# Decoder layer with two attentions and a quantised feed-forward part: normalising passes on ScalarE, softmax row sums by folds on GpSimd, and a new order of all engines

## The chip, the cores and the metric

The kernel runs on one core of one Trainium2 chip. The metric is the device time of one execution in microseconds; the kernel before has a median of 298.39 us over three runs (296.78 to 298.64). The core has five engines that run their own instruction streams and meet at semaphores: TensorE (PE, with its weight loads PEld), VectorE (DVE), ScalarE (ACT), GpSimd (POOL) and SyncE (SP), which here only issues DMA.

## What is computed

The input is x, 32 sequences of 64 tokens of 256 values, and a context of the same size. Float32 comes in and goes out. Cut to what matters:

```python
x = x + attn(layernorm(x))                  # 16 heads of 16, causal softmax(q k / 4), then Wo
x = x + xattn(layernorm(x), ctx, mask)      # q from x, k and v from ctx, scores clipped to +-50,
                                            # masked keys -50, softmax, Wo, times residual scale,
                                            # then a layernorm of its own with gamma and beta
x = x + ffn(layernorm(x))                   # rows quantised to 8 bits, weights to -1, 0, 1:
                                            # down(quant(silu(gate(q)) * up(q)))
layernorm(x) = (x - mean(x)) / sqrt(var(x) + 1e-5)
softmax(s)   = exp(s - max(s)) / sum(exp(s - max(s)))
```

## The kernel before

The 2048 rows are cut into 16 tiles of 128 rows (two sequences each), numbered n = 0 to 15. Each tile goes through first attention (names ending in A, or q1, k1, v1), second attention (B, q2, k2, v2), the layernorm of its output (D), and the feed-forward part (C, u, h, hs, down, fin). Nothing is looped: each step of a tile is a small function `do_step(n)`, and at the end of each engine's block stands a list, written out by hand, of all its calls for all 16 tiles. This list is the order of that engine, and an instruction that waits holds up everything behind it in its list. So tiles overlap only as far as the five lists let them. Most tiles of SBUF are rings of two (`ring(...)`), x1 has four copies, x2 three, xin six, ctx_sb three. PSUM has eight banks, and tables at the top of the file (XT_A, QK_1, SC_A, UP_0 and so on) say which bank each step of each tile uses. Because of the rings and the banks, PE's list also has explicit waits on other engines' semaphores between its calls.

What the change touches:

- A layernorm ahead of an attention: `do_statsA` (L999) and `do_mvA` (L1006) on DVE give mean and variance; `do_vepsA` (L289) and `do_rstdA` (L294) on POOL give 1/sqrt(var + eps); `do_xnA` (L1013) on DVE applies both in one pass over 128x256 values; PE turns the result and ACT copies it out of PSUM (`do_xnT_A`, L408). The second attention has the same steps with B, and `do_xnB` is L1064.
- Softmax of first attention: DVE takes the row maxima of the 16 heads in one pass over 128x1024 scores in PSUM (`do_negmax`, L1018) and subtracts them in two halves (`do_sub0` L1024, `do_sub1` L1028); ACT takes the exponentials in two halves (`do_expA0` L440, `do_expA1` L444); DVE sums each row of 64 in one pass over 128x1024 (`do_sumA`, L1033) and inverts 16 sums (`do_rsumA`, L1038); POOL multiplies in two halves (`do_probN0` L299, `do_probN1` L304); PE turns the halves.
- Second attention is not divided before its product with the values, and its own sums come out of the matmul, so there is no sumB.
- Feed-forward part of a tile on DVE: `do_u0`, `do_h0`, `do_u1`, `do_h1` and two maxima (`do_hmax0`, `do_hmax1`), each over 128x512, then five short ones (`do_hs1` to `do_hs4`, `do_hd`).
- Once per kernel, in the first 60 us, DVE sums the absolute weights of the feed-forward part in three passes (L981) and, with ACT, rounds and quantises them (L1239, L994, L995, L556, L560).
- `hold_clock(n, bank)` (L675) issues n small matmuls into a free bank whose result nobody reads. There are 278 of them: 64 at the start, 13 in between, 201 behind the last steps of second attention.

Of the kernel before, what the change touches and what calls it, by code (L numbers as in the profile page):

```python
# [10 lines left out]
ALU = mybir.AluOpType  # L11
# [35 lines left out]
XT_A = (0, 3, 1, 0, 0, 4, 1, 7, 0, 2, 0, 5, 4, 7, 7, 4)  # L47
QK_1 = (0, 3, 1, 0, 7, 4, 7, 2, 3, 1, 7, 6, 4, 7, 4, 0)
V_1 = (2, 1, 5, 2, 6, 5, 1, 1, 4, 3, 2, 5, 3, 0, 6, 6)
SC_A = tuple(score_set(*k) for k in ((4, 1), (2, 1), (1, 1), (1, 1), (0, 1), (2, 1), (4, 1), (4, 1), (4, 1), (3, 1), (3, 1), (0, 1), (2, 1), (0, 1), (1, 1), (3, 1)))  # L50
PT_0 = (5, 5, 1, 4, 1, 0, 0, 3, 0, 1, 6, 2, 1, 4, 3, 2)
PT_1 = (7, 0, 5, 7, 0, 2, 2, 0, 0, 2, 5, 7, 2, 7, 6, 6)
PV_A = (7, 0, 5, 6, 0, 2, 2, 0, 0, 0, 5, 7, 5, 7, 6, 6)
Y_A = (7, 0, 5, 0, 2, 2, 1, 5, 0, 4, 5, 2, 5, 7, 6, 6)
XT_B = (6, 3, 2, 1, 1, 0, 7, 7, 6, 0, 5, 4, 4, 6, 2, 0)
Q_2 = (6, 3, 4, 2, 1, 0, 7, 7, 7, 1, 3, 5, 5, 7, 2, 0)
K_2 = (1, 2, 5, 7, 7, 2, 5, 6, 3, 4, 6, 5, 1, 7, 5, 0)
V_2 = (4, 7, 1, 6, 2, 1, 6, 7, 1, 5, 5, 0, 7, 6, 7, 0)
SC_B = tuple(score_set(*k) for k in ((4, 1), (4, 1), (0, 1), (3, 1), (3, 1), (0, 1), (0, 1), (2, 1), (3, 1), (0, 1), (1, 1), (2, 1), (2, 1), (2, 1), (2, 1), (0, 1)))
PV_B = (1, 2, 4, 7, 4, 7, 6, 2, 2, 5, 5, 0, 1, 6, 2, 5)  # L60
OT_B = (0, 3, 4, 7, 5, 7, 6, 6, 2, 5, 5, 0, 1, 6, 2, 5)
Y_B = (0, 2, 4, 7, 5, 7, 6, 0, 5, 5, 5, 0, 7, 6, 2, 5)
XQT = (4, 2, 0, 6, 7, 7, 1, 4, 7, 1, 2, 0, 6, 4, 0, 1)
UP_0 = ((4, 5), (2, 0), (2, 3), (6, 0), (0, 1), (0, 6), (6, 7), (0, 1), (7, 1), (3, 4), (3, 4), (3, 4), (6, 5), (4, 5), (0, 7), (1, 0))
UP_1 = ((7, 6), (5, 6), (1, 0), (4, 1), (0, 1), (1, 2), (6, 7), (2, 3), (0, 2), (1, 5), (7, 1), (4, 7), (4, 7), (7, 0), (6, 4), (4, 6))
H_T = (7, 1, 4, 5, 7, 6, 5, 6, 2, 6, 5, 6, 6, 5, 0, 0)
DOWN = (7, 1, 4, 5, 7, 6, 7, 6, 7, 2, 5, 6, 6, 5, 0, 0)
W_SUM = 5
BV_T = 2
BV_Y = 6  # L70


def decoder_layer(nc, xs, ctxT, mask, wq1, wk1, wv1, wo1, wq2, wk2, wv2, wo2, vectors, wgu, wdn,
                  out):
    ctx = ExitStack()
    with ctx:
# [163 lines left out]
        def _(pool):  # L240
# [51 lines left out]
            def do_rstdA(n):  # L292
                pool.wait_ge(sems["vepsA"], n + 1)
                pool.tensor_tensor(rstdA(n)[:], vepsA(n)[:], nhalf[:], ALU.pow)\  # L294
                    .then_inc(sems["rstdA"], 1)
# [1077 lines left out]
```

## Time and profile before

| what | value |
|---|---|
| median of three runs | 298.39 us (296.78 to 298.64) |
| the profiled execution's own time | 297.6 us |
| span of the profile, first to last instruction | 295.7 us |
| PE busy, matmuls | 273.6 us (93%) |
| PEld busy, weight loads | 223.2 us (75%) |
| DVE busy | 258.8 us (88%) |
| ACT busy | 213.4 us (72%) |
| POOL busy | 125.7 us (43%) |
| mean granted TensorE clock | 0.994 |

The span leaves out 1.9 us of the profiled execution's time, which lie outside of its instructions. Busy time of PE is the union of pipelined matmuls, whose ends are modelled, so a high share does not mean that PE works at its peak; the hold_clock matmuls count in it too. The mean of an instruction includes a latency that overlaps with the next one on its engine; where instructions follow each other without a gap, the distance of their starts is shorter than their duration.

### The profile page before, as it was taken

To read this page: it belongs to the slowest core of one execution; us is meant where nothing else is said; L and a number is where in the kernel's file an instruction comes from. 1 tells how busy PE (TensorE), PEld (TensorE's weight loads), DVE (VectorE), ACT (ScalarE), POOL (GpSimd) and SP (SyncE) were. 2 spreads that over 40 slices of the span, in tenths; PEclk is the share of its full clock that TensorE was granted. 3 is DMA by queue.
4 is the path that set the end of the run, shared out by engine and by line. 5 is a ranking of instruction groups with operands and counts; after the bars stand their busy time and mean duration, and the time that the engine had idled before them with its cause. 6 is when DMAs were issued, how large, how long until landed. Compare 5 with 4: busy or idle time off the path is not lost.

```text
span 295.7 us, 9519 instructions
## 1 busy us (share of the span) xinstructions
PE 273.6 (93%) x3855; PEld 223.2 (75%) x3872; DVE 258.8 (88%) x696; ACT 213.4 (72%) x469; POOL 125.7 (43%) x215
## 2 busy tenths in 40 slices
PE   6988789999999999799999999899999999979785
PEld 6877577887888788597787788688787786567564
DVE  2569999999699799698998997898998999998991
ACT  2575569788678887786696889579786886655543
POOL 7222367466738225554343542532354624322100
PEclk9999999999999999999999999999999999979999
DMA  7980010001011001001000010000020000001001
GB/s 229 400 349 6 2 37 22 18 5 35 4 23 34 21 20 55 0 21 38 19 29 12 0 40 20 20 0 20 21 55 3 18 3 20 20 1 38 0 20 38
DMA packets 8683, 12.68 MB, mean 43 GB/s; under 512 B 1088, under 2 KB 7232, under 8 KB 8384
## 3 DMA queue, kind: packets, MB, share of 16 engines
q1 hardware_dynamic: 7344, 10.10, 10.3%
q10 hardware_dynamic: 1296, 1.98, 1.9%
q8 instruction: 31, 0.51, 0.7%
q14 instruction: 12, 0.10, 0.1%
HBM read 9.97 MB, written 2.10 MB: 41 GB/s over the span
## 4 chain that ended last, share of the span: by engine, by line
PE 39%; DVE 38%; ACT 10%; issue 5%; DMA 5%; ACTq 1%; POOL 1%; POOLq 0%; DVEq 0%
PE psum L617 12%; PE psum L623 8%; PE psum L629 5%; PE psum L671 3%; PE psum L645 3%; DMA ctx_sb<-in_ctxT 3%; DVE negmax L1018 3%; PE psum L663 3%; DVE wabs L981 2%; DVE hh L1163 2%; DMA xin<-in_xs 2%; DVE hh L1158 2%; DVE hh L1177 2%; DVE sumA L1033 2%; DVE x L1103 2%
## 5 line engine op out<-in xcount | busy, mean ns | idle before, releaser
L299 POOL TENSOR_TENSOR probN<-probA,rsumA 128x512 f32<-128x512 f32 x16 | 17.0, 1062 | 37.1 <-DVE rsumA L1038 37.1
L671 PE MATMUL psum<-wgu_q,xqT 128*128 128x512 bf16 x111 | 28.4, 379 | 3.5 <-issue 0.8
L536 ACT ACTIVATE hr<-hh,codedc,hsc 128x1024 f32<-128x1024 f32 x16 | 19.9, 1242 | 5.2 <-DVE hsc L1206 5.0
L1018 DVE TENSOR_REDUCE negmax<-psum 128x16 f32<-128x1024 f32 x16 | 19.4, 1215 | 3.8 <-PE psum L645 3.8
L677 PE MATMUL psum<-identb 128*128 128x128 bf16 x278 | 20.1, 239 | 2.5 <-POOL roundc L258 2.5
L327 POOL TENSOR_SCALAR probB<-expB,hi_all 128x1024 f32<-128x1024 f32 x16 | 18.1, 1128 | 10.1 <-ACT expB L509 10.0
L671 PEld LDWEIGHTS psum<-wgu_q,xqT 128*128 128x128 bf16 x128 | 11.5, 98 | 13.4 <-DVE hh L1177 0.9
L1033 DVE TENSOR_REDUCE sumA<-probA 128x16 f32<-128x1024 f32 x16 | 19.3, 1208 | 2.4 <-ACT probA L444 2.4
L677 PEld LDWEIGHTS psum<-identb 128*128 128x128 bf16 x278 | 19.1, 109 | 2.7 <-POOL roundc L258 2.4
L663 PEld LDWEIGHTS psum<-vB,probB 128*64 128x64 f32 x512 | 16.2, 138 | 6.5 <-DVE hh L1163 2.3
L332 POOL TENSOR_SCALAR vepsD<-mvD 128x1 f32<-128x1 f32 x16 | 5.8, 360 | 35.4 <-DVE mvD L1090 35.3
L663 PE MATMUL psum<-vB,probB 128*64 128x34 f32 x512 | 18.0, 225 | 2.5 <-DVE hh L1163 1.8
L541 ACT ACTIVATE hT<-psum 128x1024 bf16<-128x1024 int16 x16 | 16.4, 1023 | 4.9 <-PE psum L629 4.8
L322 POOL TENSOR_TENSOR x1b<-x,vectors_sb 128x256 f32<-128x256 f32 x16 | 11.8, 738 | 17.2 <-DVE x L1103 15.4
L629 PE MATMUL psum<-ident,probN 128*128 128x128 f32 x128 | 18.4, 277 | 0.5 <-ACT expB L509 0.5
L623 PE MATMUL psum<-xnTA,wq 128*128 128x128 f32 x128 | 17.6, 281 | 1.3 <-ACT xnTA L408 0.8
L623 PEld LDWEIGHTS psum<-xnTA,wq 128*128 128x128 f32 x128 | 15.8, 191 | 3.0 <-ACT xnTA L408 1.2
L509 ACT ACTIVATE expB<-psum 128x1024 f32<-128x1024 f32 x16 | 16.5, 1030 | 1.6 <-PE psum L645 1.4
L623 PE MATMUL psum<-ctx_sb,wk 128*128 128x128 f32 x128 | 17.3, 278 | 0.4 <-DMA ctx_sb<-in_ctxT 0.4
L617 PE MATMUL psum<-wdn_q,hT 128*128 128x256 bf16 x128 | 16.9, 275 | 0.8 <-ACT hT L541 0.8
L623 PE MATMUL psum<-xnTA,wk 128*128 128x128 f32 x128 | 17.6, 280 | 0.0
L623 PE MATMUL psum<-xnTB,wq 128*128 128x128 f32 x128 | 17.3, 278 | 0.0
(152 smaller groups left out, 842.5 us busy)
## 6 DMA issues: line engine op xcount, KB each, us to landing
xin<-in_xs SPq DMA_DIRECT2D x16, 128.0 KB, 2.9
wgu_f<-in_wgu SPq DMA_DIRECT2D x1, 2048.0 KB, 14.1
out<-fin SPq DMA_DIRECT2D x16, 128.0 KB, 1.7
ctx_sb<-in_ctxT SPq DMA_DIRECT2D x13, 128.0 KB, 2.2
wdn_f<-in_wdn SPq DMA_DIRECT2D x1, 1024.0 KB, 15.9
vectors_sb<-in_vectors ACTq DMA_DIRECT2D x1, 514.5 KB, 8.4
wv<-in_wv ACTq DMA_DIRECT2D x2, 256.0 KB, 5.5
wk<-in_wk SPq DMA_DIRECT2D x2, 256.0 KB, 5.0
```

What stands on the lines that cost most here:

```text
L299: pool.tensor_tensor(probN(n)[:, 0:8], exp_rows(n)[:, 0:8], rsumA(n)[:, 0:8].unsqueeze(2).broadcast_to([P, H // 2, S]), ALU.mult)\
L327: pool.tensor_scalar(probB(n)[:], expB(n)[:], hi_all[:, n:n + 1], E_LO, ALU.min, ALU.max)\
L509: act.activation(expB(n)[:], score_banks(SC_B[n]), ACT.Exp, scale=SCALE)\
L536: act.activation(hr(n)[:], hh(n)[:], ACT.Identity, bias=codedc[:], scale=hsc(n)[:, 2:3])\
L617: last = pe.matmul(dst, x[:, c, :], w[:, c, :], start=(c == 0), stop=(c == n - 1))
L623: last = pe.matmul(dst[:, o * P:(o + 1) * P], w[:, c, o * P:(o + 1) * P], x[:, c, :], start=(c == 0), stop=(c == CC - 1))
L629: last = pe.transpose(dst[:, c * P:(c + 1) * P], src[:, c * P:(c + 1) * P], idt[:])
L663: last = pe.matmul(bank(k)[h * S:(h + 1) * S, n * VW:(n + 1) * VW], prob[:, n % PC, (n // PC) * P + h * S:(n // PC) * P + (h + 1) * S], v[ ...
L671: last = pe.matmul(bank(k), x[:, c, :], wgu_q[:, c, f0:f0 + HALF], start=(c == 0), stop=(c == CC - 1))
L677: pe.matmul(bank(free, P), identb[:], identb[:], start=True, stop=True)
L1018: dve.tensor_reduce(negmax(n)[:].rearrange("p (r m) -> p r m", r=PC), score_rows(SC_A[n]), AX.X, ALU.max, negate=True)\
L1033: dve.tensor_reduce(sumA(n)[:], probA(n)[:].rearrange("p r (m k) -> p (r m) k", k=S), AX.X, ALU.add)\
```

## The change

1. `do_xnA` and `do_xnB` leave DVE. ACT does both passes, as an Identity activation with a scale and a bias per row: x times rstd plus shift. The shift, minus mean times rstd, is a new short instruction on POOL for each (`do_shiftA`, `do_shiftB`), between rstd and the pass.
2. The row sums of first attention: POOL adds the two halves of each row of 64 exponentials (`do_fold32_0`, `do_fold32_1`, eight heads each, 128x256 results), then the halves of the result (`do_fold16_0`, `do_fold16_1`, 128x128 results). DVE's `do_sumA` then sums rows of 16 instead of 64 (128x256 in place of 128x1024).
3. All five lists and the bank tables are new. Some waits become explicit where neighbours in a list could be relied on before; `do_x1` no longer waits on x1b, and `do_mvB` no longer on xnB. PE starts with v2(0) and k2(0) instead of xn_t_A(0). There are 175 hold_clock matmuls: 64 at the start, 25 and 19 in between, 67 behind the last steps of second attention. In DVE's list, the feed-forward passes of tile 13 now come before yD(15), the first DVE step behind the last output projection of second attention; before, they came behind it.

```diff
+            def do_shiftA(n):
+                pool.wait_ge(sems["rstdA"], n + 1)
+                pool.tensor_scalar(shiftA(n)[:], mvA(n)[:, 0:1], rstdA(n)[:], -1.0, ALU.mult, ALU.mult)\
+                    .then_inc(sems["shiftA"], 1)
...
+            def do_fold32_0(n):
+                pool.wait_ge(sems["expA0_done"], n + 1)
+                pool.tensor_tensor(fold32(n)[:, 0:8], exp_rows(n)[:, 0:8, 0:32], exp_rows(n)[:, 0:8, 32:64], ALU.add)\
+                    .then_inc(sems["fold32_0_done"], 1)
+
+            def do_fold16_0(n):
+                pool.wait_ge(sems["fold32_0_done"], n + 1)
+                pool.tensor_tensor(fold16(n)[:, 0:8], fold32(n)[:, 0:8, 0:16], fold32(n)[:, 0:8, 16:32], ALU.add)\
+                    .then_inc(sems["fold16_0_done"], 1)
...
+            def do_xnA(n):
+                act.wait_ge(sems["shiftA"], n + 1)
+                if n >= 2:
+                    act.wait_ge(sems["xn_t_A"], n - 1)
+                act.activation(xnA(n)[:], xin(n)[:], ACT.Identity, bias=shiftA(n)[:], scale=rstdA(n)[:])\
+                    .then_inc(sems["xnA_ready"], 1)
...
+            def do_xnB(n):
+                act.wait_ge(sems["shiftB"], n + 1)
+                act.activation(xnB(n)[:], x1(n)[:], ACT.Identity, bias=shiftB(n)[:], scale=rstdB(n)[:])\
+                    .then_inc(sems["xnB_ready"], 1)
...
-            def do_xnA(n):
-                dve.wait_ge(sems["rstdA"], n + 1)
-                if n >= 2:
-                    dve.wait_ge(sems["xn_t_A"], n - 1)
-                dve.tensor_scalar(xnA(n)[:], xin(n)[:], mvA(n)[:, 0:1], rstdA(n)[:], ALU.subtract, ALU.mult)\
-                    .then_inc(sems["xnA_ready"], 1)
...
             def do_sumA(n):
-                dve.wait_ge(sems["expA1_done"], n + 1)
-                dve.tensor_reduce(sumA(n)[:], probA(n)[:].rearrange("p r (m k) -> p (r m) k", k=S), AX.X, ALU.add)\
+                dve.wait_ge(sems["fold16_0_done"], n + 1)
+                dve.wait_ge(sems["fold16_1_done"], n + 1)
+                dve.tensor_reduce(sumA(n)[:], fold16(n)[:], AX.X, ALU.add)\
                     .then_inc(sems["sumA_ready"], 1)
```

The ends of PE's two lists, from the last output projection of second attention on:

```diff
-            hold_clock(22, 3)
-            do_o_t_B(15); do_down(11); do_yB(15); do_xq_t(13); pe.wait_ge(sems["fin_ready"], 12); do_h_t(12)
-            pe.wait_ge(sems["yD_ready"], 16); do_up0(13); do_up1(13); do_down(12)
-            hold_clock(75, 3)
-            do_xq_t(14); do_up0(14); do_up1(14); do_h_t(13); do_xq_t(15)
-            hold_clock(10, 3)
...
+            do_pvB(15); pe.wait_ge(sems["h0_done"], 14); do_h_t(12); do_o_t_B(15); do_down(12); do_yB(15)
+            hold_clock(24, 6)
+            pe.wait_ge(sems["yD_ready"], 16); do_h_t(13); do_xq_t(14)
+            hold_clock(13, 7)
+            do_down(13); do_up1(14); do_up0(14); do_xq_t(15); do_up0(15); do_up1(15)
```

## Rows read from the trace of the kernel before

**Rows 1.** Page, part 1: busy us (share of the span) and instructions of each engine.
```profile
PE 273.6 (93%) x3855; PEld 223.2 (75%) x3872; DVE 258.8 (88%) x696; ACT 213.4 (72%) x469; POOL 125.7 (43%) x215
```

**Rows 2.** Page, part 4: the chain that ended last, shares by engine.
```profile
PE 39%; DVE 38%; ACT 10%; issue 5%; DMA 5%; ACTq 1%; POOL 1%; POOLq 0%; DVEq 0%
```

**Rows 3.** Stretches: us, engines' busy us (instructions), clock, DMA share, GB/s.
```profile
0.00:20.00 20.00, 17.07 (x178) 15.40 (x178) 8.89 (x28) 8.88 (x26) 9.90 (x35) 1.00 0.92 340
20.00:40.00 20.00, 16.37 (x269) 13.64 (x270) 20.00 (x24) 11.56 (x30) 5.97 (x7) 1.00 0.10 32
40.00:60.00 20.00, 18.79 (x263) 15.75 (x262) 19.80 (x41) 17.59 (x40) 13.08 (x18) 1.00 0.08 21
...
160.00:180.00 20.00, 19.95 (x245) 16.66 (x242) 19.30 (x57) 15.29 (x36) 8.56 (x14) 1.00 0.05 16
...
260.00:280.00 20.00, 17.04 (x205) 14.22 (x207) 18.58 (x69) 10.47 (x15) 4.09 (x9) 0.91 0.04 14
```

**Rows 4.** Chain that ended last, pieces in order of time: start us, us, what.
```profile
23.36 1.12 DVE sumA L1033
...
26.94 1.11 DVE xnA L1013
28.05 2.19 DVE wabs L981
```

**Rows 5.** Groups by line: what leaves or shrinks on DVE, and two nearest reductions.
```profile
L1033 DVE TENSOR_REDUCE sumA<-probA 128x16 f32<-128x1024 f32 x16 | 19.3, 1208 | 2.4 <-ACT probA L444 2.4
L1168 DVE TENSOR_REDUCE hmax<-hh 128x1 f32<-128x512 f32 x16 | 10.8, 676 | 0.0
L1013 DVE TENSOR_SCALAR xnA<-xin,mvA,rstdA 128x256 f32<-128x256 f32 x16 | 9.4, 590 | 2.8 <-POOL rstdA L294 2.8
L1064 DVE TENSOR_SCALAR xnB<-x,mvB,rstdB 128x256 f32<-128x256 f32 x16 | 8.4, 527 | 1.0 <-POOL rstdB L315 1.0
L1123 DVE TENSOR_REDUCE amax<-xcC 128x1 f32<-128x256 f32 x16 | 6.6, 412 | 0.3
```

**Rows 6.** Groups by line, ACT: nearest to the new passes, and the weight group.
```profile
L536 ACT ACTIVATE hr<-hh,codedc,hsc 128x1024 f32<-128x1024 f32 x16 | 19.9, 1242 | 5.2 <-DVE hsc L1206 5.0
L541 ACT ACTIVATE hT<-psum 128x1024 bf16<-128x1024 int16 x16 | 16.4, 1023 | 4.9 <-PE psum L629 4.8
L420 ACT ACTIVATE kbd<-psum,head 128x256 f32<-128x256 f32 x16 | 7.8, 490 | 0.0
L408 ACT ACTIVATE xnTA<-psum 128x256 f32<-128x256 f32 x16 | 6.2, 390 | 1.4 <-PE psum L629 1.2
```

**Rows 7.** Groups by line, POOL: nearest to folds and shifts, and the longest wait.
```profile
L299 POOL TENSOR_TENSOR probN<-probA,rsumA 128x512 f32<-128x512 f32 x16 | 17.0, 1062 | 37.1 <-DVE rsumA L1038 37.1
L322 POOL TENSOR_TENSOR x1b<-x,vectors_sb 128x256 f32<-128x256 f32 x16 | 11.8, 738 | 17.2 <-DVE x L1103 15.4 <-DVE x L1045 1.6
L332 POOL TENSOR_SCALAR vepsD<-mvD 128x1 f32<-128x1 f32 x16 | 5.8, 360 | 35.4 <-DVE mvD L1090 35.3
L310 POOL TENSOR_SCALAR vepsB<-mvB 128x1 f32<-128x1 f32 x16 | 4.0, 250 | 16.4 <-DVE mvB L1057 16.4
```

**Rows 8.** One line each, L1013 and L1118: duration ns min/median/max over 16.
```profile
L1013 DVE TENSOR_SCALAR xnA<-xin,mvA,rstdA x16: 383/406/1191, 5.9 to 177.3; 128x256 f32<-128x256 f32 x16
L1118 DVE TENSOR_SCALAR xcC<-x,mvC x16: 333/349/987, 84.5 to 276.6; 128x256 f32<-128x256 f32 x16
```

**Rows 9.** Instructions in order of time, the last tiles, PE and DVE.
```profile
266.63 1.03 PE L617 MATMUL psum<-wo,oTB 128*128 128x256 f32 x4
...
270.93 4.35 PE L677 MATMUL psum<-identb 128*128 128x128 bf16 x75
...
283.96 0.68 DVE L1158 SCALAR_TENSOR_TENSOR hh<-th,psum 128x512 f32<-128x512 f32 x1
...
288.73 0.47 DVE L1215 SCALAR_TENSOR_TENSOR fin<-psum,hsc,x 128x256 f32<-128x256 f32 x1
```

**Rows 10.** Groups by line, PE: weight loads of the held-clock matmuls.
```profile
L677 PEld LDWEIGHTS psum<-identb 128*128 128x128 bf16 x278 | 19.1, 109 | 2.7 <-POOL roundc L258 2.4
```

**Rows 11.** Instructions in order of time, the start: first work of PE and DVE.
```profile
7.96 0.39 PE L629 MATMUL psum<-ident,xnA 128*128 128x128 f32 x2
...
21.08 2.28 DVE L981 TENSOR_REDUCE wabs<-wgu_f 128x1 f32<-128x2048 f32 x1
```

## The prediction: what the change will do to the time

> **What bounds the kernel now.** I read the page's busy times first. Four streams stand close together: PE 273.6 us of matmuls, DVE 258.8, ACT 213.4, and POOL far off with 125.7 [rows 1]. PE's figure needs correcting, since its busy time is a union of pipelined matmuls and counts the held-clock ones. Its weight loads are a better measure. Without those of the held clock they are busy for 223.2 - 19.1 = 204.1 us [rows 1, 10]. In the densest stretch I found, 160 to 180 us, where PE hardly pauses, the weight loads fill 16.66 of 20 us [rows 3]. At that density the kernel's whole matmul work needs 204.1 / (16.66 / 20) = 245 us. So by real work the order is DVE 259, PE 245, ACT 213, POOL 126, in a span of 295.7: DVE is the fullest, PE is right behind.
>
> The stretches say when. From 20 to 60 us DVE is busy for 39.8 of 40 us, while PE's weight loads take 13.64 and 15.75 per 20 us: this is the phase in which the weights are summed and quantised, and DVE alone sets its length. From 60 us on DVE and PE take turns (in 160 to 180 us they have 19.30 and 19.95 of 20). In 260 to 280 us DVE has 18.58 and PE 17.04, a good part of it held-clock work [rows 3]. The chain of work that ended last agrees: 39% PE, 38% DVE, 10% ACT, 1% POOL [rows 2]. DVE's 38% are 112 us of its 259: a microsecond of DVE work lies on the chain with a weight of 112 / 259 = 0.43. ACT's is 29.6 / 213 = 0.14, POOL's 3 / 126 = 0.02. The removed work is itself on the chain, for example sumA at 23.36 and xnA at 26.94, directly in front of a weight sum [rows 4].
>
> **The change, part by part.** Sums are against the profiled execution, 297.6 us (span 295.7 plus 1.9 outside of it); it lies 0.8 us under the median of 298.39.
>
> *VectorE.* xnA takes 16 x 590 ns = 9.4 us and xnB 16 x 527 ns = 8.4 us; both leave. sumA shrinks from 128x1024 to 128x256. The nearest row of that size, amax, takes 412 ns; the 128x512 maximum, 676 ns, is an upper bound [rows 5]. I take 412: 16 x (1208 - 412) = 12.7 us (8.5 at the upper bound). Together 30.5 us; DVE goes from 258.8 to 228.3.
>
> *ScalarE.* 32 new passes of 128x256 from SBUF with a scale and a bias per row. Without either, from PSUM, this size takes 390 ns (xnTA); with a scale per row 490 (kbd). The same kind as the new one, hr, takes 1242 at 1024 columns against 1023 for a plain copy, so 219 more: upper bound 390 + 219 = 609 [rows 6]. I take 550, between the bounds: 32 x 0.55 = 17.6 us (15.7 to 19.5). ACT goes to 231 us.
>
> *GpSimd.* A fold to 32 adds two inputs into 256 values per row. x1b does exactly that much and takes 738 ns; half of probN's 1062 is the lower bound. A fold to 16 writes 128 values. It lies between the shortest instruction, 250 ns, and 738; I take 490 [rows 7]. Per tile 2 x (0.74 + 0.49) = 2.46 us, for 16 tiles 39 us (25 to 47). The 32 shifts are one-column instructions like veps, 250 to 360 ns: 32 x 0.3 = 9.6 us. POOL goes to about 175 us, 59% of today's span. It has room: ahead of probN alone it waits 37.1 us today, ahead of vepsD 35.4 [rows 7].
>
> *Collisions between DVE and POOL.* xnA usually takes 406 ns but up to 1191, xcC usually 349 but up to 987 [rows 8]: now and then such a pass stands still for about 0.65 to 0.8 us. xnA's mean of 590 holds 184 ns of this for each, and this part goes with xnA; it is counted in the 30.5 us. The passes that stay (xcC, xrC, x2, uD) may meet it more often, as POOL's work grows by 39%. If 4 more of these 64 passes stall for 0.64 us, it is 2.6 us of DVE. The Trainium skill ("SBUF — State Buffer", Who interferes with whom) says that such DVE passes and GpSimd share a port pair as an exclusive lock, and that the second one blocks; "Perfetto Trace Analysis", Optimizing Scalar/DVE Operations, warns that moving work between these two engines might therefore not help. The long outliers on rows 8 agree with a lock. By that rule DVE's long sum, a reduction, never met the lock, while the folds that take its place on POOL can block other passes of DVE; what that could cost is the second rival below.
>
> *On the chain.* With the weights above: DVE (30.5 - 2.6) x 0.43 = 12.0 us off; ACT 17.6 x 0.14 = 2.5 on; POOL 48.6 x 0.02 = 1.0 on. What hides the POOL work is that tiles overlap; where that cover is gone, the folds' 2.46 us stand ahead of sumA in the softmax of a tile, and behind them in POOL's list wait probN, clip, x1b and the rstd instructions, for which PE and DVE wait. Each shift also puts 0.3 us into a layernorm, in front of the pass on ACT.
>
> *Order, end.* After yB(15), which starts at 266.63, the span goes on for 29 us. DVE has three feed-forward tiles behind it, each 288.73 - 283.96 = 4.8 us, and PE fills its pauses with held-clock matmuls, 75 of them in 4.35 us at one place [rows 9]. In the new list one of the three tiles comes before yD(15), into the time in which PE is busy with attention anyway; 201 - 67 = 134 fewer held matmuls, at 58 ns each 7.8 us, say the same from PE's side. I take 4.8 us off, between 0 (it only comes earlier and delays yB(15) as much) and 7.8.
>
> *Order, start.* PE's first work starts at 7.96 [rows 11]. It now begins with v2(0) and k2(0), which wait for weights, and xnA(0) is on ACT. The first scores no longer have k2(1) and v2(1) in front of them. But the weight sum at 21.08 [rows 11] needs the large weight transfer, so little of this is kept: 1 us off, between +1 and -2. The x and context loads keep their place relative to their users; with 0.04 to 0.10 of the DMA engines in use behind 20 us [rows 3] I cost SP's new order at nothing. A load that comes behind a wait in SP's list would show as DVE's statsA waiting on xin.
>
> *Sum.* 297.6 - 12.0 + 2.5 + 1.0 - 4.8 - 1.0 = 283.3 us. A second way: today the span is 295.7 - 258.8 = 36.9 us longer than the work of the fullest engine. After the change the fullest is PE with 245 us, in front of ACT 231 and DVE 228.3 + 2.6 = 231. With the same 36.9 us on top this is 281.9, plus 1.9 outside the span 283.8. Both point to **283 us** as the median, 5% less than before.
>
> **The rivals.**
> *PE alone sets the pace (faster still).* With DVE relieved, PE could run densely from 8.0 to yB(15). It does all of its 245 us but some 7.6 for two feed-forward tiles, and then the end takes 29 - 4.8 = 24.2: 8.0 + 237.4 + 24.2 = 269.6, plus 1.9 = 271.5. This is a floor; halfway to it, 277. For it: in 160 to 180 us PE is dense although DVE is at 19.30. Against it: three engines within 6% of each other in fixed lists wait for each other more often than one full and two lighter ones.
> *The gain is lost again on the lock (no change).* If each of the 64 passes that stay on DVE and read SBUF beside POOL stood still once for 0.64 us, that is 41 us of DVE, 17.6 on the chain in place of 1.1: 283.3 + 16.5 = 299.8; with half of them 291. For it: outliers of 987 and 1191 ns are there today. Against it: medians of 406 and 349 show that most passes meet nothing, with POOL busy 43% of the time. A scalar engine that sets the pace, at 231 us of work, would come out in the same place.
> *The softmax of first attention gets longer and sets the pace (slower).* Its place is exp, folds, sumA, rsumA, probN. Per tile it gains 2.46 us of folds and loses 0.8 on sumA; with two more hand-overs, estimated at 0.2 us each, 2.1 us. On the path of all 16 tiles this is 33 us less the 1.0 counted for POOL, 315; it decides from half of the tiles on (283.3 + 16 = 299). For it: DVE must have the sum before POOL can go on, and the rings have two copies. Against it: POOL waits 37.1 us for rsumA today because DVE gets to sumA late, not because it has no work itself, and tiles overlap.
> *The new lists hold no gain by themselves:* without the 4.8 and the 1.0 the sum is 289.
>
> **How the numbers follow.** Likeliest, the sum with its own bounds: 0.6; its range is 278 to 290 (order at the end 0 to 7.8, sumA and ACT at their bounds). PE alone, 271 to 278: 0.15. No change, 295 to 301: 0.13. Slower, over 301: 0.12. The range reaches from 274 to 296, which leaves out about 0.04 below and 0.16 above. A measurement can tell about 1%, 3 us, from no change. Faster than 295.4: 0.6 + 0.15 + a little of the third case, 0.8. Within 1%: 0.1. Slower: 0.1.
>
> **What would show it.** In the profile after: DVE busy near 230 us, ACT near 231, POOL near 175; a new sumA near 412 ns; ACT passes near 550 ns; folds near 740 and 490 ns; from 20 to 60 us more weight-load time than 13.64 and 15.75 per 20 us; the end after yB(15) near 24 us. Against it: xcC and xrC with medians well above 350 ns (the lock); sumA waiting for POOL in many tiles, PE behind probN (the slower softmax); PE idle behind ACT (ScalarE). A lower granted clock at the end is a risk of fewer held matmuls; today it was 0.91 in 260 to 280 us [rows 3]. The prediction is wrong if the engines' sums come out so and the span doesn't follow: then the lists, not the loads, set the time.

## The result, and the profile after

The changed kernel has a median of 299.54 us over seven runs (297.80 to 301.86), the kernel before, on the same chip, 297.63 us (296.74 to 298.64). The ratio is 1.007, 95% interval 1.0039 to 1.0101. 283 us was predicted. So the change costs 0.7%, a small loss that is clear of the noise, where a gain of 5% was forecast.

All times and ratios below are against runs of before taken beside the kernel in question. The changed kernel did not run beside the experiments, so a difference to it is a difference of two ratios, good to 0.4 to 0.5% of the time. One of the four runs of `new_order_old_engines` took 486.51 us, at a granted clock of 0.592, and is left out of its numbers below.

The page of the changed kernel, part 1 (busy time, share of the span of 296.2 us, instructions):

```profile
PE 271.3 (92%) x3750; PEld 217.3 (73%) x3769; DVE 238.1 (80%) x664; ACT 228.2 (77%) x501; POOL 169.0 (57%) x311
```

Against [rows 1] DVE has 20.7 us less, ACT 14.8 more, POOL 43.3 more. The work went where the change says, and the span is the same. Part 4 of that page, the chain that ended last:

```profile
PE 48%; ACT 20%; DVE 14%; POOL 9%; issue 5%; DMA 2%; ACTq 0%; DVEq 0%; POOLq 0%
```

DVE's part of the chain fell from 38% [rows 2] to 14% of 296 us, 112 us to 41. PE, ACT and POOL took all of it over. The stretches of 20 us (start and end, length, then busy us and instructions of PE, PEld, DVE, ACT and POOL, clock, DMA share, GB/s):

```profile
20.00:40.00 20.00, 18.38 (x276) 15.31 (x261) 17.85 (x27) 16.53 (x41) 13.54 (x23) 1.00 0.08 28
40.00:60.00 20.00, 17.27 (x302) 14.47 (x301) 12.62 (x25) 17.50 (x39) 16.18 (x23) 1.00 0.06 16
60.00:80.00 20.00, 19.56 (x286) 16.32 (x284) 18.73 (x53) 16.25 (x43) 17.34 (x31) 1.00 0.05 15
...
100.00:120.00 20.00, 19.55 (x340) 15.81 (x342) 12.63 (x31) 17.92 (x37) 8.64 (x13) 1.00 0.09 29
...
260.00:280.00 20.00, 16.64 (x194) 12.26 (x195) 18.95 (x66) 12.72 (x21) 4.92 (x9) 1.00 0.07 22
280.00:296.20 16.20, 8.48 (x72) 6.10 (x72) 9.68 (x26) 6.68 (x8) 0.00 (x0) 0.89 0.05 16
```

From 20 to 40 us PE's weight loads gained what the lighter DVE should give them: 15.31 against 13.64 [rows 3]. From 40 to 60 us they lost it again, 14.47 against 15.75, with DVE now busy for only 12.62 of 20 us. That is not a stretch in which DVE sets the length. POOL has 16.18 and 17.34 us in the two stretches from 40 to 80. In order of time (start us, us), this is what happens there:

```profile
40.51 0.73 POOL L310 TENSOR_TENSOR fold<-probA 128x256 f32<-128x256 f32 x1 [1.59 <-ACT probA L507]
41.20 1.71 POOL L354 TENSOR_TENSOR x1b<-x,vectors_sb 128x256 f32<-128x256 f32 x1
42.87 1.17 POOL L320 TENSOR_TENSOR fold<-probA 128x256 f32<-128x256 f32 x1
43.99 1.04 POOL L336 TENSOR_TENSOR probN<-probA,rsumA 128x512 f32<-128x512 f32 x1
45.12 0.23 POOL L342 TENSOR_SCALAR vepsB<-mvB 128x1 f32<-128x1 f32 x1
45.18 0.63 PE L715 MATMUL psum<-ident,probN 128*128 128x128 f32 x4 [1.60 <-POOL probN L336]
...
46.31 1.35 POOL L347 TENSOR_TENSOR rstdB<-vepsB,nhalf 128x1 f32<-128x1 f32 x1
46.85 1.09 POOL L325 TENSOR_TENSOR fold<-fold 128x128 f32<-128x128 f32 x1
48.03 0.59 POOL L358 TENSOR_SCALAR shiftB<-mvB,rstdB 128x1 f32<-128x1 f32 x1
...
48.65 0.60 ACT L532 ACTIVATE xnB<-x,shiftB,rstdB 128x256 f32<-128x256 f32 x1 [1.80 <-POOL shiftB L358]
```

POOL works off one instruction behind the other, and two engines wait at its end: PE 1.60 us for a probN that has two folds and an x1b of 1.71 us in front of it, ACT 1.80 us for a shift that has a fold in front of it. The groups by line (busy us in all, mean ns, then the wait ahead of them):

```profile
L1116 DVE TENSOR_REDUCE sumA<-fold 128x16 f32<-128x256 f32 x16 | 6.5, 408 | 2.0 <-POOL fold L315 1.6 <-POOL fold L325 0.3
L1167 DVE SCALAR_TENSOR_TENSOR uD<-yD,mvD,vectors_sb 128x256 f32<-128x256 f32 x16 | 8.8, 551 | 0.1
L1190 DVE TENSOR_SCALAR xcC<-x,mvC 128x256 f32<-128x256 f32 x16 | 7.9, 496 | 0.2
```

```profile
L462 ACT ACTIVATE xnA<-xin,shiftA,rstdA 128x256 f32<-128x256 f32 x16 | 9.6, 602 | 0.8 <-POOL shiftA L305 0.8
L532 ACT ACTIVATE xnB<-x,shiftB,rstdB 128x256 f32<-128x256 f32 x16 | 9.5, 596 | 4.8 <-POOL shiftB L358 4.7
```

```profile
L310 POOL TENSOR_TENSOR fold<-probA 128x256 f32<-128x256 f32 x16 | 11.8, 741 | 14.9 <-ACT probA L507 14.9
L315 POOL TENSOR_TENSOR fold<-fold 128x128 f32<-128x128 f32 x16 | 7.5, 470 | 0.3
```

The durations of the single instructions are nearly those predicted. The tail, PE in order of time:

```profile
272.76 1.03 PE L703 MATMUL psum<-wo,oTB 128*128 128x256 f32 x4
...
286.91 0.61 PE L715 MATMUL psum<-identb,hr 128*128 128x128 bf16 x8 [4.17 <-ACT hr L618]
```

yB(15), the first of these rows, starts at 272.76 where it started at 266.63 [rows 9]. The end behind it takes 296.2 - 272.8 = 23.4 us (29 before, 24.2 predicted). So the end is 5.6 us shorter and begins 6.1 us later. The start gained a little: the three weight sums begin at 19.69, 24.66 and 26.84 us, where they began at 21.08, 27.97 and 33.74. But the maximum of tile 4's scores begins at 58.10, before it was 48.15.

### The profile page after: what moved, and what is told of

Read it like the earlier page. It is cut to its first block, busy times and chain, and to the rows that moved or that the text cites. A ratio compares the mean times of both kernels' runs of the same rounds, so it can differ in the third digit from the quotient of the medians.

```text
span 296.2 us, 9486 instructions
## 1 busy us (share of the span) xinstructions
PE 271.3 (92%) x3750; PEld 217.3 (73%) x3769; DVE 238.1 (80%) x664; ACT 228.2 (77%) x501; POOL 169.0 (57%) x311
## 4 chain that ended last, share of the span: by engine, by line
PE 48%; ACT 20%; DVE 14%; POOL 9%; issue 5%; DMA 2%; ACTq 0%; DVEq 0%; POOLq 0%
PE psum L703 14%; PE psum L709 11%; PE psum L715 7%; PE psum L749 4%; PE psum L731 4%; PE psum L757 4%; ACT hr L618 2%; DMA wv<-in_wv 2%; ACT expB L591 2%; PE psum L741 2%; ACT hT L623 2%; DVE hh L1246 1%; POOL probN L330 1%; POOL x1b L354 1%; DVE hh L1231 1%
## 5 line engine op out<-in xcount | busy, mean ns | idle before, releaser
L363 POOL TENSOR_SCALAR probB<-expB,hi_all 128x1024 f32<-128x1024 f32 x16 | 18.3, 1146 | 15.2 <-ACT expB L591 14.7
L1099 DVE TENSOR_REDUCE negmax<-psum 128x16 f32<-128x1024 f32 x16 | 19.4, 1215 | 5.5 <-PE psum L731 5.5
L715 PE MATMUL psum<-ident,probN 128*128 128x128 f32 x128 | 19.4, 278 | 2.3 <-POOL probN L336 1.6
L310 POOL TENSOR_TENSOR fold<-probA 128x256 f32<-128x256 f32 x16 | 11.8, 741 | 14.9 <-ACT probA L507 14.9
L757 PEld LDWEIGHTS psum<-wgu_q,xqT 128*128 128x128 bf16 x128 | 11.4, 98 | 11.3 <-ACT xqT L602 0.6
L336 POOL TENSOR_TENSOR probN<-probA,rsumA 128x512 f32<-128x512 f32 x16 | 17.2, 1075 | 3.5 <-DVE rsumA L1121 3.5
L703 PE MATMUL psum<-wdn_q,hT 128*128 128x256 bf16 x128 | 17.5, 282 | 1.2 <-ACT hT L623 1.2
L330 POOL TENSOR_TENSOR probN<-probA,rsumA 128x512 f32<-128x512 f32 x16 | 17.1, 1067 | 1.8 <-DVE rsumA L1121 1.8
L715 PEld LDWEIGHTS psum<-ident,probN 128*128 128x128 f32 x128 | 14.3, 141 | 4.8 <-issue 2.8
L354 POOL TENSOR_TENSOR x1b<-x,vectors_sb 128x256 f32<-128x256 f32 x16 | 12.7, 793 | 8.9 <-DVE x L1175 5.5
L320 POOL TENSOR_TENSOR fold<-probA 128x256 f32<-128x256 f32 x16 | 12.1, 755 | 9.2 <-ACT probA L512 9.1
L703 PE MATMUL psum<-wv,ctx_sb 128*128 128x256 f32 x64 | 16.9, 388 | 0.4 <-ACT vA L492 0.2
## 6 DMA issues: line engine op xcount, KB each, us to landing
wdn_f<-in_wdn SPq DMA_DIRECT2D x1, 1024.0 KB, 15.5
```

The lines of the kernel that those rows point to most:

```text
L330: pool.tensor_tensor(probN(n)[:, 0:8], exp_rows(n)[:, 0:8], rsumA(n)[:, 0:8].unsqueeze(2).broadcast_to([P, H // 2, S]), ALU.mult)\
L336: pool.tensor_tensor(probN(n)[:, 8:16], exp_rows(n)[:, 8:16], rsumA(n)[:, 8:16].unsqueeze(2).broadcast_to([P, H // 2, S]), ALU.mult)\
L363: pool.tensor_scalar(probB(n)[:], expB(n)[:], hi_all[:, n:n + 1], E_LO, ALU.min, ALU.max)\
L703: last = pe.matmul(dst, x[:, c, :], w[:, c, :], start=(c == 0), stop=(c == n - 1))
L715: last = pe.transpose(dst[:, c * P:(c + 1) * P], src[:, c * P:(c + 1) * P], idt[:])
L757: last = pe.matmul(bank(k), x[:, c, :], wgu_q[:, c, f0:f0 + HALF], start=(c == 0), stop=(c == CC - 1))
```

## The experiments

Moved work was put into an old list at the place in time at which the trace shows its inputs ready; no list was planned anew. The orders are called old and new, with engines old (as before) or new (as in the change).

### Two orders, two moves

`old_short_sum`, the old kernel with less work on DVE and no more anywhere:

```diff
-dve.tensor_reduce(sumA(n)[:], rows_of_64(probA(n)), ...)
+dve.tensor_reduce(sumA(n)[:], rows_of_64(probA(n))[:, :, 0:16], ...)
```

> The kernel before with one edit: sumA adds up 16 of the 64 columns of each head, so this kernel leaves three quarters of that sum out. Nothing else differs; no work goes to another engine. sumA falls from 1208 to some 412 ns, so DVE loses 12.7 us of busy time and no other engine gains any. Theory A (the price of the prediction: a microsecond of DVE's work is on the chain with weight 0.43): 12.7 x 0.43 = 5.5 us faster, ratio 0.982. Theory B (the chain runs through DVE only where it takes turns with others, and relief of it is filled by the next wait): 0 to 2 us faster, ratio 0.993 or more.

Measured: 293.46 against 296.44 us, ratio 0.9897 (0.9876 to 0.9918), so 3.0 us. It lies between the two theories. DVE's busy time fell by 11.5 us (258.8 to 247.3), which makes 0.26 us per us (0.21 to 0.32 by the interval).

`old_order_new_engines`, both moves in the old order:

```diff
 pool:  do_rstdA(n); +do_shiftA(n)      +do_fold32_0(n); +do_fold16_0(n) behind expA0(n), same for half 1
 act:   +do_xnA(n), +do_xnB(n)          dve: -do_xnA(n), -do_xnB(n); do_sumA(n) over fold16(n)
```

> The order of before on all engines, with both moves of the change: xnA and xnB on ScalarE at the place in time where DVE had them, each shift right behind its rstd on GpSimd, the four folds of a tile behind their exp. Theory A (chain weights): -12.0 + 2.5 + 1.0 = 8.5 us faster than before, ratio 0.972. Theory B (DVE's relief brings little, the folds and shifts lengthen softmax and layernorm of a tile): 0 to 6 us slower than before, ratio 1.00 to 1.02. Over 1.04 would say that the old order cannot take the moves at all.

Measured: 316.81 us, ratio 1.0681 (1.0654 to 1.0709): 20.4 us slower, beyond both theories. It is also over the 1.04 named above: the old order, with the moves put in at these places, cannot take them.

`new_order_old_engines`, the reverse: the new lists without folds and shifts, xnA and xnB on DVE, sumA over 64 columns. So that DVE may run ahead as the new list wants it, mean and rstd have six copies, and PE's transposes wait for the ACT instruction that xn used to follow.

> The order of the changed kernel with the work back on its old engines: no folds, sumA over all 64 columns on DVE, xnA and xnB on DVE, placed by time; the layernorm statistics have 6 copies in place of 2 so that DVE may run ahead as the new list wants it. Theory A (the new lists are worth 4.8 + 1.0 us by themselves): 5.8 us faster than before, ratio 0.98. Theory B (the new lists are fitted to the new durations and bring nothing alone): 0 to 9 us slower than before, ratio 1.00 to 1.03.

Measured: 307.40 us, ratio 1.0343 (1.0309 to 1.0378), 10.2 us slower by the ratio, a little beyond theory B. The added waits and the places chosen for the old work are in this price; what they cost apart wasn't measured.

`new_full_sum`, the changed kernel with `do_fold...` taken out of POOL's list and `do_sumA` over the 64 columns of probA:

> The changed kernel without its folds: sumA adds all 64 columns on DVE again, behind both exp; the xn passes stay on ScalarE. DVE gains 12.7 us of busy time, POOL loses the 39 us of folds. Theory A (chain weights): 12.7 x 0.43 - 0.8 = 4.7 us slower than the changed kernel, 304 us, ratio to before 1.02. Theory B (DVE is no longer what sets the pace, POOL's queue with the folds is on the path): the same time as the changed kernel or up to 5 us less, ratio to before 0.99 to 1.007.

Measured: 301.51 us, ratio 1.017 (1.0128 to 1.0211), 1% or 3.0 us over the changed kernel. Theory A had the direction, and about two thirds of its 4.7 us.

`old_fold` and `old_xn_act`, each move alone in the old order:

> The kernel before with the folds alone: fold32 and fold16 of each half on GpSimd right behind its exp, sumA of 128x256; xnA and xnB stay on DVE. Theory S (the folds lengthen the softmax of a tile: 2.46 us of folds less 0.8 us of shorter sum plus hand-overs, about 2.1 us, in more than half of the tiles): most of the 20 us that the old order loses with both moves is here, 12 to 20 us slower than before, ratio 1.04 to 1.07. Theory X (the normalising passes on ScalarE are the trouble): at most 5 us slower, or faster by what 12.7 us less of DVE brought alone (3 us), ratio 0.99 to 1.015.

> The kernel before with the normalising passes alone on ScalarE, each with its shift on GpSimd; the row sums stay whole on DVE. Theory S: the passes cost little, -17.8 us of DVE at the 0.24 that the shortened sum alone showed is -4.3, +17.6 us of ACT at 0.14 is +2.5, with the shifts about -1.5 us, ratio 0.99 to 1.01. Theory X: ScalarE's list takes them at the wrong moments and each tile's layernorm gets longer, 10 to 20 us slower, ratio 1.03 to 1.07.

Measured: folds alone 312.52 us, ratio 1.0526 (1.0496 to 1.0555), 15.5 us slower; passes alone 299.74 us, 1.0094 (1.0066 to 1.0122), 2.7 us slower. Theory S holds for the folds. For the passes the ratio lies in its range, but it expected them 1.5 us faster and they are slower. In the profile of `old_fold`, the waits by engine name the reader of the folds (us in total, times, longest):

```profile
DVE sumA L1057 <- POOL fold L316: 23.0, 14, 3.9
```

`new_xn_dve`, the change with the folds but its passes back on DVE (with the same copies and waits as above):

> The changed kernel with xnA and xnB back on DVE, placed by time, and the folds kept; the layernorm statistics have 6 copies in place of 2. DVE 18 us more, ACT 18 us less than in the changed kernel. Theory 1 (in the new order ScalarE, with 20% of the chain, is what holds it back: 18 x 0.26 = 4.7 off, DVE with 42 of 238 us on the chain, 18 x 0.18 = 3.2 on): about 1.5 us faster than the changed kernel, ratio to before 1.00. Theory 2 (DVE is still nearest to the bound; its pass takes the slot of a fixed list that has no room for it): 3 to 8 us slower than the changed kernel, ratio to before 1.015 to 1.035.

Measured: 300.48 us, ratio 1.0129 (1.0102 to 1.0156), 0.6% above the changed kernel: between the theories. The eight kernels together, ratios to before:

| | old engines | passes on ACT | folds on POOL | both |
|---|---|---|---|---|
| old order | 1 | 1.009 | 1.053 | 1.068 |
| new order | 1.034 | 1.017 | 1.013 | 1.007 |

Each column alone reads differently in the two rows. In the old order either move costs; in the new order either gains, and both gain 2.7%, 8 us. The new order costs 3.4% with the old work in it; with both moves in it, it is 6.1% of before's time cheaper than the old order with them. Neither part of the change has a price of its own.

### What the folds cost

`new_short_sum`, the changed kernel without folds, sumA straight over 16 of the 64 columns:

> The changed kernel without its folds and with sumA over 16 of the 64 columns of probA, so three quarters of that sum are left out: DVE as light as in the changed kernel, POOL 39 us lighter, and no fold between exp and sumA. Theory H (the new lists hide the folds): the time of the changed kernel within 1 us, ratio to before 1.003 to 1.01. Theory F (the folds are on the path; POOL's share of its chain is 9%, 27 of 169 us, so 39 x 0.16 = 6.2 us): 4 to 8 us faster than the changed kernel, ratio to before 0.98 to 0.993.

Measured: 295.81 us, ratio 0.9966 (0.9943 to 0.9988), 1.04% or 3.1 us under the changed kernel. So theory H fell, and theory F has the direction with less than its 4 to 8 us. Step by step the starts of the two traces part in the first 60 us (by 2 to 2.5 us) and are 2 to 3 us apart to the end. Read from that, the new order hides most of the folds but those of the first tiles, where the rows from 40.51 on show them in the way.

This kernel and `new_full_sum` differ in nothing but the columns that sumA adds, 16 against 64, the very edit of `old_short_sum` in the new order. First `new_full_sum`, then `new_short_sum`:

```profile
PE 272.6 (90%) x3750; PEld 217.2 (72%) x3769; DVE 248.5 (83%) x664; ACT 228.6 (76%) x501; POOL 132.8 (44%) x247
PE 270.5 (92%) x3750; PEld 217.2 (74%) x3769; DVE 237.2 (81%) x664; ACT 228.0 (78%) x501; POOL 132.4 (45%) x247
```

11.3 us less of DVE are worth 1.0170 - 0.9966 = 2.0% or 6.1 us here, 0.54 us per us (0.42 to 0.66). In the old order the same edit gave 0.26. So the price of a microsecond of DVE also depends on the order in which it stands.

In the old order the same folds are dear. `old_fold_idle` keeps them at their place but nobody reads them:

```diff
+pool: the four folds of a tile, as in old_fold
 dve:  do_sumA(n) waits for exp and adds 64 columns, as before
```

> The kernel before with the folds on GpSimd as pure extra work: they run at the same places as in the run with the folds alone, but nobody uses their result; sumA adds all 64 columns on DVE as before, right behind exp. Theory L (the folds cost 16 us in the old order because they stand between exp and sumA): 0 to 3 us slower than before, ratio 1.00 to 1.01. Theory O (GpSimd's time, or its getting in the way of DVE's passes, costs it): 10 us slower or more, ratio 1.035 or more.

Measured: 309.08 us, ratio 1.0409 (1.038 to 1.0438), 12.3 us slower although no engine uses a fold. Theory L fell. `old_fold_late` takes from them the wait for exp too, by a place behind probN1, with `act.wait_ge(fold16_1_done, n - 1)` ahead of the exp that writes over their input:

> The folds again as pure extra work in the kernel before, unused, but all four of a tile right behind probN1 of that tile on GpSimd: there they never wait for exp, and probN has nothing new in front of it; the next exp into the same copy of probA waits until they have read it. With them in front of probN the extra work cost 12.3 us. Theory Q (a fold that waits for exp at the head of GpSimd's list holds up the rstd, shift and x1b instructions behind it; 26 us of POOL's waits there): without that wait the same 39 us cost at most 5 us, ratio 1.00 to 1.017. Theory O (the 39 us of work do it, in the stretch from 40 to 100 us, where POOL then has 15 to 17.6 of 20 us, or by the port that it shares with DVE): 9 us slower or more, ratio 1.03 or more.

Measured: 311.38 us, ratio 1.0494 (1.0441 to 1.0547), 14.7 us. POOL's wait in front of the folds is gone and the cost isn't, so theory Q fell too. What remains is the work itself, and where it falls. The stretches of `old_fold_idle`, then two of the kernel before:

```profile
40.00:60.00 20.00, 17.30 (x238) 14.09 (x235) 16.90 (x34) 15.79 (x35) 15.42 (x22) 0.91 0.07 21
60.00:80.00 20.00, 18.45 (x313) 15.30 (x314) 18.53 (x37) 14.74 (x38) 17.64 (x28) 1.00 0.05 16
80.00:100.00 20.00, 19.48 (x300) 15.78 (x300) 16.51 (x46) 15.23 (x38) 15.07 (x26) 1.00 0.08 22
100.00:120.00 20.00, 19.64 (x256) 15.87 (x255) 17.91 (x52) 16.57 (x37) 8.32 (x17) 1.00 0.05 15
120.00:140.00 20.00, 16.91 (x272) 13.12 (x271) 14.67 (x35) 11.90 (x30) 13.12 (x20) 0.91 0.10 28
```

```profile
60.00:80.00 20.00, 20.00 (x390) 15.96 (x392) 16.88 (x38) 16.34 (x43) 14.00 (x22) 1.00 0.06 16
80.00:100.00 20.00, 19.79 (x276) 16.10 (x278) 18.13 (x59) 15.13 (x36) 10.36 (x19) 1.00 0.11 28
```

From 40 to 100 us POOL has 48.1 of 60 us (37.4 before), and 8.32 of the next 20. Its mean over the span, 53%, says nothing of that. By the starts of the same steps in the two traces, 7 of the 12 us are lost by 110 us and 10.5 by 140. That it is the crowding in these stretches is read from the profile; no run thinned the folds out in the old order. The granted clock is 0.91 from 40 to 60 and from 120 to 140 us, where before has 1.00; a part of the 12 us goes with it, and isn't separated. POOL's part of the chain in this kernel:

```profile
DVE 37%; PE 29%; POOL 14%; ACT 9%; issue 6%; DMA 4%; SPq 0%; POOLq 0%; DVEq 0%; ACTq 0%
```

POOL's 1% [rows 2] has become 14%. Collisions with DVE look like a small part: DVE's busy time rose by 3.9 us, to 262.7, and 3.9 at 0.26 to 0.54 is 1 to 2 us; POOL's own probN and x1b are no longer than before (1055 and 735 ns against 1062 and 738). And `old_fold`, whose folds are used, costs 15.5 us with 3.0 us of relief in it, 18.5 in all: 12.3 for the load, 6.2 for standing between exp and sum. The split takes the two prices as if they added up. In `old_fold_late` the added wait of exp is a part of the price that isn't separated, and so is the clock, 0.91 from 40 to 100 us.

Does POOL weigh on the kernel before? `old_no_eps` leaves the small constant of the layernorms out:

```diff
-do_vepsB(n); do_rstdB(n)      # var + eps, then the power
+do_rstdB(n)                   # the power of the variance itself; A, C and D alike
```

> The kernel before with the veps instruction of all four layernorms left out: rstd takes the variance directly, so the small constant is not added. 64 instructions of 250 to 360 ns on GpSimd fewer, some 19 us of POOL, and each of the 64 layernorm paths 0.3 us and one hand-over shorter; PE, DVE and ACT keep their work. The prediction's price (POOL 0.02): 0.4 us faster, ratio 0.999. If GpSimd's list is on the path as the extra folds say (12.3 us for 39): 19 x 0.31 = 6 us faster, ratio 0.98. In between: it matters only when more is put there than it holds now, 1 to 3 us, ratio 0.99 to 0.997.

Measured: 295.49 us, ratio 0.9972 (0.9953 to 0.999). POOL's busy time fell by 19.4 us, the time by 0.8: 0.04 us per us. The 0.02 of the chain is within the interval of that (0.015 to 0.07), for work taken away. For the folds added in the old order it is too small by a factor of 17: 12.3 us for 36.6 of busy time is 0.34. In the new order it is 3.1 us for 36.6, 0.08.

### What sets the time of the changed kernel

Six kernels that only leave work out. `old_lighter_dve` has the short sum and both maxima of hh over 128 of 512 columns, `new_light_dve` these maxima alone, `new_light_pe` and `old_light_pe` one of the two matmuls of each sum in q2 and k2, `new_light_act` the edit below, and `new_light_all` the three of the new order at once:

```diff
-act.activation(hr(n)[:], hh(n)[:], ...)
+w = F if n < 2 else 256
+act.activation(hr(n)[:, 0:w], hh(n)[:, 0:w], ...)
```

> The kernel before with sumA over 16 of 64 columns and the maxima of hh over 128 of 512 columns: no work goes to another engine, DVE has 25.4 us less (233 us, what the changed kernel gives it). The prediction priced this at 0.43: 10.9 us, ratio 0.963. The 0.24 of the shortened sum alone gives 6.1 us, ratio 0.98. If relief of DVE saturates because PE's list is behind it: 4 us, ratio 0.987.

> The changed kernel with both maxima of hh over 128 of their 512 columns, so three quarters of that maximum are left out: 32 passes of 676 ns shrink to about 0.28 us, 12.7 us less for DVE. Theory P and theory W alike say that DVE has been relieved enough: 12.7 x 0.18 (its share on the chain of the changed kernel) = 2.3 us faster than the changed kernel, ratio to before 0.999; the last two tiles give some 1.5 us of it. The prediction's price of 0.43 would make it 5.5 us, ratio 0.988.

> The changed kernel with half of the matmuls of q2 and k2 left out (the second half of the sum over the input columns), 64 fewer of 128x128 in f32; nothing else differs. At 0.2 to 0.28 us each PE has some 14 us less to do. Theory P (PE, with 48% of the chain, sets the pace of the changed kernel): 14 x 0.5 = 7 us or more faster than the changed kernel, ratio to before 0.985 or less. Theory W (the waits of a tile's chain across four engines set it, each engine having room): 0 to 3 us faster than the changed kernel, ratio 0.997 to 1.007.

> The changed kernel with hr over 256 of its 1024 columns from the third tile on (the rest of the row is left from earlier tiles): 14 passes of 1242 ns shrink to about 0.42 us, 11.5 us less for ACT, and each feed-forward tile's path is 0.8 us shorter. If ACT paces the changed kernel (228 us busy, 20% of the chain): 11.5 x 0.26 = 3 us or more faster than it, ratio to before 0.997 or less; the last two tiles alone, whose hr lies on the path of the end, give about 1 us of that. If ACT has room: 1 us, ratio 1.003.

> The kernel before with half of the matmuls of q2 and k2 left out, the same edit that made the changed kernel 0.8% (2.5 us) faster. Theory P (before is paced by PE and DVE in turns, PE's 39% of the chain): 14 x 0.39 = 5.5 us faster, ratio 0.982. Theory W (most of PE's time lies between waits for others): 2 to 3 us faster, ratio 0.99 to 0.993.

> The changed kernel with the three edits at once that were run singly: half of q2 and k2 left out, hr over 256 of 1024 columns from the third tile on, the maxima of hh over 128 of 512 columns. Singly they gave 2.5, 1.1 and 2.8 us. Theory T (three engines of equal load hold each other: relief of one is caught by the next): together much more than the sum of 6.4, 12 us or more faster than the changed kernel, ratio to before 0.967 or less. Theory W (hand-overs and one tile's path through four engines set the time, loads add up little by little): 5 to 8 us, ratio 0.98 to 0.99.

| kernel | busy time taken off | ratio to before | against its base |
|---|---|---|---|
| old_lighter_dve | DVE 24.5 | 0.9761 (0.9717 to 0.9805) | -7.1 us, 0.29 per us |
| old_light_pe | PE 8.5 (weight loads 13.3) | 0.9899 (0.9864 to 0.9934) | -3.0 us |
| new_light_dve | DVE 11.9 | 0.9979 (0.9948 to 1.0011) | -0.9% |
| new_light_pe | PE 9.9 (weight loads 12.1) | 0.9987 (0.9961 to 1.0012) | -0.8% |
| new_light_act | ACT 8.5 | 1.0032 (1.0008 to 1.0055) | -0.4% |
| new_light_all | all three | 0.9842 (0.9808 to 0.9875) | -2.3% |

In the old order relief of DVE doesn't saturate at 25 us. In the new order none of these three reliefs gives 1% (that of ACT is no larger than the noise of the comparison), and three together give 2.3%, the sum of the single ones (0.9 + 0.8 + 0.4 = 2.1). So it is not three full engines that catch each other's relief (theory T fell, theory W's 5 to 8 us came true with 6.8), and these runs show none of the three pacing the changed kernel alone. That its time consists of many short pieces on all engines is read from the chain, and no run shows it by itself. It is not the engine alone that sets the price either: the maxima of hh, 11.9 us of DVE, are worth 0.23 us per us in the new order, and the sum's 11.3 us were worth 0.54. Part 4 of `old_lighter_dve` beside it:

```profile
PE 65%; DVE 16%; ACT 10%; DMA 3%; issue 3%; ACTq 1%; DVEq 0%
```

There DVE's share went to PE alone, and the kernel got 7 us faster; in the changed kernel 71 us of DVE on the chain went to PE, ACT and POOL, and the time stayed.

### A lighter form

`new_one_fold` leaves out the second fold; sumA adds 32 columns. It computes the same function.

> The changed kernel with the first fold of each half alone; sumA adds 32 columns (128x512, some 676 ns) in place of 16. The result is the same as the reference's. POOL has 15 us less, DVE 4.2 us more; between exp and sumA 0.46 us less, in sumA 0.26 more. Against the changed kernel: DVE 4.2 x 0.21 = 0.9 slower, the folds' half of the 3 us that all folds cost there, 1.2 us, faster: within 1 us of it, ratio to before 1.003 to 1.01. If this lies under 1.00 it is the best form of the change.

Measured: 299.30 us, ratio 1.0081 (1.0051 to 1.0111). POOL's 14.1 us less and DVE's 3.2 more cancel. No faithful form that was run is faster than the kernel before.

## Why the prediction was wrong

The failed step is the sum: it adds 5.8 us of gain from the new lists (4.8 at the end, 1.0 at the start) to the prices of the moves, as if each held whatever the other did. Changes in us of about 297, by the ratios of the eight kernels (each to about 1.5 us). The prediction has no line for one move alone; its prices are split here between the two, with the collisions put to the folds:

| step | predicted | measured one way | measured the other way |
|---|---|---|---|
| passes to ACT, with shifts, alone | -5.0 | +2.8 in the old order | -5.1 in the new order |
| folds and short sum, alone | -3.6 | +15.6 in the old order | -6.4 in the new order |
| both moves | -8.5 | +20.2 in the old order | -8.1 in the new order |
| the new lists | -5.8 | +10.2 with the old work | -18.1 with the moved work |
| all | -14.3 | +2.1 | +2.1 |

Read through the new order, the moves gave what was predicted (8.1 us for 8.5), and the lists alone missed: they cost 10.2 us where 5.8 of gain stood. Read through the old order, the moves missed by 29 us and the lists by 12 the other way. Both readings are of the same four kernels. The agreement of 8.1 with 8.5 doesn't prove the chain's weights: the weight of DVE alone was measured between 0.23 and 0.54. The prediction's last sign of being wrong came true: the engines' sums came out nearly as said, and the span didn't follow. What in the new lists costs the 10.2 us stays open.

1. **Sizes of the moved work: nearly right.** sumA 408 ns (412 predicted), passes on ACT 602 and 596 (550, bound 609), folds 741 and 755 to 32 (740) and 470 and 499 to 16 (490), shifts 267 and 287 (300). ACT has 228.2 us (231) and POOL 169.0 (175). DVE's busy time came out at 238.1, not 231. The durations of DVE's groups fell by 26.7 us in all, 304.4 to 277.7, its busy time only by 20.7: neighbouring instructions overlap in the records, and a group's durations are more than what leaves the engine. The Trainium skill ("Perfetto Trace Analysis", Optimizing Scalar/DVE Operations) says that a profiled latency holds a part that overlaps with the next instruction; the two sums here agree.

2. **"A microsecond of DVE work lies on the chain with a weight of 0.43": not a price that holds in both orders.** Measured by relief alone it is 0.26 and 0.29 in the old order. There the 20.7 us that really left make 5.7 us in place of 12.0. In the new order it is 0.54 for the sum and 0.23 for the maxima of hh, and 0.43 lies between them.

3. **"POOL 48.6 x 0.02 = 1.0 on": mis-sized in both orders, and by far the most in the old one.** There 0.04 holds for work taken away and 0.34 for the folds put in, of which 24 of 64 start between 40 and 100 us; the folds alone are 12 us. In the new order they are 3.1 us (0.08). The passes on ACT with their shifts belong here too: alone they cost 2.7 us net of 14.1 us of relief (3.7 us at 0.26), so 6.4 where 2.5 was put down.

4. **Order: the length of the end was right, its gain wasn't kept.** The end is 23.4 us (24.2 predicted), but it begins 6.1 us later: the prediction's lower bound for this term, 0, said just that ("it only comes earlier and delays yB(15) as much"). That the feed-forward passes put ahead of yD(15) make the delay isn't shown; half of it, 2.8 us, goes away with the folds (yD(15) at 271.11 in `new_short_sum`, 273.95 here). The 1.0 at the start is there in the weight sums, 1.4 us earlier, and gone by tile 4. The lists also do something that the prediction didn't price: they stretch first attention over time, as the maximum of tile 7's scores shows, in the old order (first fence) and in the new one (second):

```profile
70.52 1.21 DVE L1018 TENSOR_REDUCE negmax<-psum 128x16 f32<-128x1024 f32 x1
```

```profile
103.57 1.23 DVE L1099 TENSOR_REDUCE negmax<-psum 128x16 f32<-128x1024 f32 x1 [0.55 <-PE psum L731]
```

16 of the 64 folds start between 40 and 100 us, 24 in `old_fold_idle`, though POOL still has 45.5 of 60 us there (48.1). That this stretching hides the folds, and that it is what the 10.2 us are spent on, is a guess that no run tried by itself.

5. **Rivals.** No change came true, 299.5 against the 299.8 named, but not by its mechanism: xcC is at 496 ns (418 before) and uD at 551 (477), their medians hardly moved (360 and 485 ns against 349 and 478), and all groups that stayed on DVE rose by 3.9 us together, not by 41. ACT as pace setter, which that rival names beside the lock, has `new_light_act` against it: 8.5 us less of ACT gave 0.4%, no more than noise. The softmax that gets longer was real in the old order, with 6.2 us in the path and 12.3 in the load, and the new order takes most of it back. That 316.8 us came out for 315 named is chance: the 315 has 33 us in the path, and the gain of the lists taken off. PE alone as pace setter fell (`new_light_pe`).

6. **The second way** (the fullest engine plus today's 36.9 us) gave the same 283 and seemed to confirm the first. The 36.9 were what lay beside DVE. Beside PE's 245 us of work the span left 295.7 - 245 = 50.7 us before, and 296.2 - 245 = 51.2 after. Putting DVE's gap on top of PE's work took for granted that the waits shrink with DVE.

## What to carry to other kernels

An engine's share of the chain prices work taken off it only roughly: for DVE's 0.43, 0.23 to 0.54 was measured, by which work it was and in which order; for POOL's 0.02, 0.04. It doesn't price work put on another engine: read the busy time of the receiving engine in the stretches into which the work falls, not its mean over the span. A move and the order that was planned for it are one change (one move cost 5.3% in one order and gained in the other), so the two gains can't be added; and before a relief is trusted, leave the work out for one run.

## What the hardware showed

- DVE's instructions overlap in the records by 45.6 us over 696 (304.4 of durations in 258.8 busy), some 65 ns each.
- Passes of ACT over 128x256 with scale and bias take 585 to 635 ns, as long as the same pass took DVE with its stalls (590) and much longer than DVE's median without (406, [rows 8]).
- An x1b on POOL, 0.73 us by the median, took 1.71 beside DVE's quantising of weights (at 41.20), and a one-column rstdB 1.35 us (median 0.57).
- After PE had stood still for 4.17 us in front of 286.91, its clock was granted at 0.62 of 2.4 GHz over the stretch that follows, that is, at the level of 1.2 GHz for most of it; behind it, full again:

```profile
287.00:291.50 4.50, 4.50 (x46) 3.98 (x46) 2.20 (x8) 2.41 (x3) 0.00 (x0) 0.62 0.00 0
291.50:296.20 4.70, 1.70 (x20) 1.18 (x17) 0.48 (x1) 0.88 (x1) 0.00 (x0) 1.00 0.16 56
```

- How much a little clock is worth shows in the ten runs of `old_no_eps`: six with a mean granted clock of 0.999 or 1.000 took 295.20 to 295.53 us, four with 0.994 took 295.90 to 296.27, about 0.7 us more. Of the changed kernel's seven runs, three at 0.994 took 297.80 to 298.95 us, three at 0.989 took 299.54 to 299.84, and one at 0.983 took 301.86.
